# A three-layer interaction tower on one core: the gram in half tiles on two row groups, with four instead of five result banks for layer 1

## Chip, cores and metric

One core of one Trainium2 chip. The metric is the device time of one execution, in microseconds (us).

## What is computed

1,024 samples with 39 embeddings of 16 numbers each go through three interaction layers of 128 outputs, and the sums over the 16 numbers through a small network:

```python
def _cin_layer(X0, Xi, W, b):              # three times
    Wr = W.reshape(H, F0_, Fi)
    return jnp.einsum('hjk,bjd,bkd->bhd', Wr, X0, Xi) + b[None, :, None]
...
Xi = X0 = e                                # e: (1024, 39, 16), gathered from 39 tables
for W, b in Ws:
    Xi = _cin_layer(X0, Xi, W, b)
    res.append(Xi.sum(axis=2))
z = jnp.concatenate(res, axis=1)
h = jnp.concatenate([z, dense_ctx], axis=1)
h = jnp.maximum(h @ W_top1 + b_top1, 0.0)
h = jnp.maximum(h @ W_top2 + b_top2, 0.0)
y = h @ W_top3
```

Only the sum over d of the third layer is needed. So the kernel forms, for each sample b, the products sum over d of X0[b,j,d] X2[b,k,d] (the "gram"), and multiplies them by the third layer's weights.

## The kernel before

Work goes by **tiles** of 128 points (8 samples times 16 numbers), 128 tiles in all. Four tiles are a **chunk** (512 points, 32 chunks), 16 tiles a **block** of 128 samples (8 blocks). The instructions of every engine are written out by hand, each engine with its own loop over `n` (tile) and `s` (ten steps in a tile); semaphores join them. `u` is the tile's place in its block (0 to 15), `d` its place in its chunk (0 to 3). Numbers of steps in constants such as `S_GRAM`, `DIAG_AT` or `W2_AT` say at which step an engine does something besides layer 1.

- **Layer 1** is the bulk. At each step TensorE (PE) fills one result bank with three matmuls of 512 columns (L410 to L412; one step in ten has 384). The banks are a ring of `Y_BANKS` = 5: before step s it waits until the bank of five steps earlier has been read. ACT reads the banks of steps 1, 4, 6 and 9 (L580, into `prods`), DVE those of the other six (L708 to L713, into `acc`).
- **POOL** adds up the four `prods` of a tile (L321), folds them and adds `acc` (L325, L328), and writes the tile's layer-2 input x2t (L333). `prods` has one place for each of the four banks: ACT's first bank of tile n+1 waits until POOL's first addition for tile n is done. DVE's first bank of tile n+1 waits for L328 of tile n-1. Besides, POOL issues the gathers of embeddings (L304): three for each tile from place 11 of a block to place 7 of the next, none at places 8 to 10, and none after place 7 of block 6 (blocks count from 0).
- **Layer 0** of the next chunk: seven matmuls a chunk (L390, 117 rows), on products that DVE makes (L677). `transpose_x0` (L381) puts the next chunk's embeddings into bank `gr`, from where ACT copies them (L546).
- **The gram** (L421): at step 6 of tile n, PE multiplies the x2t of tile n-2 by a block-diagonal operand `diag`, 128 rows, 320 columns (8 samples times 40). ACT makes `diag` (L559, eight instructions a chunk) and moves each result from `gr` into `gram` (L590) at step 7. `gr` is one bank, shared with `transpose_x0`.
- **The tail of a block** runs during the next block: 39 matmuls on `gram` (L435, at places 2 to 5), then three small layers (L445 to L448, L456, L463). L448 has 16 rows, the dense input; all others in that loop have 128.

All matmuls but those of layer 1 are on plain 4-byte numbers, and each of them stands in the trace as two passes, each with a weight load (LDWEIGHTS, engine PEld) of its own; those of layer 1 are one pass each.

Of the kernel before, what the change touches and what calls it, by code (L numbers as in the profile page):

```python
# [11 lines left out]
P = 128  # L12
B = 1024
F = 39
# [24 lines left out]
Y_BANKS = 5  # L39
P_SLOTS = 3  # L40
X2_SLOTS = 3
# [32 lines left out]
def cin_tower(nc, dense_ctx, ids, tables, W_top1, b_top1, W_top2, b_top2, W_top3,  # L74
# [3 lines left out]
    with ctx:  # L78
# [10 lines left out]
        mask = sb("mask", [P, TB])  # L89
# [19 lines left out]
        diag = sb("diag", [P, 2, TPC, TB, JX])  # L109
# [28 lines left out]
        gr = pb("gr")  # L138
# [13 lines left out]
        setup_done = sem("setup_done")  # L152
        ids_loaded = sem("ids_loaded")
# [8 lines left out]
        gr_ready = sem("gr_ready")  # L162
        gr_read = sem("gr_read")
# [19 lines left out]
        def esc_use(q):  # L183

            return q + max(0, TPC * (q - 1) - 2) if q else 0

        def gram_use(n):

            return n + min(CHUNKS, (n + 2) // TPC + 2)
# [8 lines left out]
        def _(sp):  # L198
# [16 lines left out]
            def load_x0a(q):  # L215

                wait(sp, pairs_made, (q - 1) * T0)
                if q >= 2:
                    sp.wait_ge(gr_ready, esc_use(q - 2) + 1)
                sp.dma_start(x0a[:, q % 2, :], bass.AP(tensor=x0_dram.tensor, offset=x0_dram.offset + q * 512,  # L220
                                                       ap=[[ROW, F], [0, SPT], [1, 512]])).then_inc(a_loaded[q % 2], 16)
# [68 lines left out]
        def _(pool):  # L290
            pool.memset(y_sb[:, :], 0.0).then_inc(y_free, 16)
            pool.memset(ident[:, :], 0.0).then_inc(consts_done, 1)
            pool.memset(mask[:, :], 1.0).then_inc(consts_done, 1)
# [3 lines left out]
            pool.affine_select(out=mask[:, :], in_=mask[:, :], compare_op=ALU.is_ge, fill=0.0,  # L297
                               base=0, pattern=[[-D, TB]], channel_multiplier=1).then_inc(consts_done, 1)
            pool.wait_ge(consts_done, 4)
            pool.affine_select(out=mask[:, :], in_=mask[:, :], compare_op=ALU.is_ge, fill=0.0,  # L300
# [49 lines left out]
        def _(pe):  # L350
# [26 lines left out]
            def transpose_x0(q):  # L377
                wait(pe, gr_read, esc_use(q))
                pe.wait_ge(a_loaded[q % 2], 16 * (q // 2 + 1))
                for d in range(TPC):  # L380
                    ins = pe.matmul(gr[:, d * F:(d + 1) * F], lhsT=x0a[:, q % 2, d * P:(d + 1) * P],  # L381
                                    rhs=ident[0:PR, 0:SPT * (F - 1) + 1:SPT], start=True, stop=True)
                ins.then_inc(gr_ready, 1)
# [46 lines left out]
            def layer2(k, n):  # L430
                if n == 0:
                    pe.wait_ge(tl_done, tl_use(k, 1))
                    pe.wait_ge(gr_read, gram_use((k + 1) * TPB - 1) + 1)
# [81 lines left out]
        def _(act):  # L515
# [24 lines left out]
            def copy_e_sc(q):  # L540
                act.wait_ge(gr_ready, esc_use(q) + 1)
# [4 lines left out]
                act.activation(e_sc[:, q % 2, :, :], gr[:, 0:TPC * F].rearrange("p (t j) -> p t j", j=F), ACT.Copy)\  # L546
                    .then_inc(gr_read, 1)

            def note_e_sc(q):

                act.wait_ge(gr_read, esc_use(q) + 1)

            def diag_blocks(q, part):
                if part == 0:
                    note_e_sc(q)
                    if q >= 2:
                        act.wait_ge(gr_ready, gram_use(TPC * (q - 1) - 1) + 1)
                for b in range(part * TB // 2, (part + 1) * TB // 2):
# [60 lines left out]
            for n in range(TILES):  # L619
                q, d = divmod(n, TPC)  # L620
                i, u = divmod(n, TPB)
                for s in range(NB):
# [7 lines left out]
                    if s == S_GRAM + 1 and n >= 2:  # L630
                        read_gram(n - 2)
# [4 lines left out]
            read_gram(TILES - 2)  # L636
            read_gram(TILES - 1)
# [5 lines left out]
        def _(dve):  # L643
# [19 lines left out]
            dve.wait_ge(consts_done, 5)  # L663
            for n in range(2):
                ins = dve.tensor_copy(diag[:, n, :, :, F],
                                      mask[:, :].rearrange("p (o b) -> p o b", o=1).to_broadcast([P, TPC, TB]))
# [24 lines left out]
            def layer1_bank(n, s):  # L691
# [3 lines left out]
                if d == 0 and e == 0:  # L695
                    dve.wait_ge(gr_read, esc_use(q) + 1)
# [56 lines left out]
```

## Time and profile before

| | |
|---|---|
| median of 3 runs (lowest, highest) | 1376.45 us (1373.61, 1376.61) |
| the profiled execution | 1375.65 us |
| its span | 1373.9 us |
| busy: PE, POOL, DVE, ACT | 96%, 79%, 74%, 55% of the span |
| chain that ended last | PE 86%, POOL 7%, DVE 3% |

Times in the trace count from the span's start. A busy PE only says that matmuls are in it, since they are pipelined and their ends are modelled; so the text reads when one matmul starts after another, not how long each lasts.

### The profile page before, as it was taken

The page shows a single profiled execution, that of the slowest core. Times are in us where ns is not written, and L with a number is a line of the kernel's source. Part 1 is how long each engine was busy: PE and PEld are TensorE (multiplying, and loading weights), DVE is VectorE, ACT ScalarE, POOL GpSimd, SP SyncE. Part 2 cuts the span into 40 slices and gives each one's busy share as a digit, 9 for nine tenths or more (in the row PEclk, how much of TensorE's full clock was granted, in tenths as well). Part 3 has the DMA queues.
Part 4 walks back from the last instruction along what each step waited for, and adds up shares of the span by engine and source line. Part 5 has one row for each costly group of instructions (what it writes and reads, how often), then busy time and mean ns, then how long its engine had stood idle before and what let it go on. Part 6 is the DMA issues. An engine that isn't in the chain of part 4 may idle for free.

```text
span 1373.9 us, 21764 instructions
## 1 busy us (share of the span) xinstructions
PE 1313.0 (96%) x5941; PEld 1013.0 (74%) x5941; DVE 1022.7 (74%) x3266; ACT 754.1 (55%) x2593; POOL 1078.7 (79%) x1090
## 2 busy tenths in 40 slices
PE   2499999999999999999999999999999999999997
PEld 2367677877778777787778777787777877787786
DVE  2178798768887688768877688776887868876881
ACT  2155565456655466546655556555665556655672
POOL 7678888887888878888788878888788886654672
PEclk9699999999999999999999999999999999999999
DMA  9431311113111131213202131111312122021000
GB/s 267 87 110 49 62 59 49 49 38 79 52 53 46 30 79 45 67 52 49 61 25 73 45 78 49 58 41 29 79 53 66 45 25 84 30 71 43 1 1 1
DMA packets 119818, 78.26 MB, mean 57 GB/s; under 512 B 83192, under 2 KB 88832, under 8 KB 119440
## 3 DMA queue, kind: packets, MB, share of 16 engines
q1 hardware_dynamic: 109712, 74.30, 19.4%
q0 software_dynamic: 9984, 2.58, 2.0%
q8 instruction: 47, 0.77, 0.2%
q14 instruction: 75, 0.61, 0.1%
HBM read 72.97 MB, written 3.87 MB: 56 GB/s over the span
## 4 chain that ended last, share of the span: by engine, by line
PE 86%; POOL 7%; DVE 3%; issue 2%; ACT 1%; DMA 1%; SPq 0%; POOLq 0%; DVEq 0%; ACTq 0%
PE y L410 19%; PE y L412 19%; PE y L411 19%; PE l L390 13%; PE tl L435 5%; PE gr L421 5%; POOL e_land L304 5%; DVE acc L713 2%; PE gr L381 1%; POOL psum L321 1%; PE tl L456 1%; PE tl L448 1%; PE tl L445 1%; POOL total L328 1%; POOL psum L325 1%
## 5 line engine op out<-in xcount | busy, mean ns | idle before, releaser
L580 ACT ACTIVATE prods<-y,e_sc 128x128 f32<-128x128 f32 x2048 | 583.5, 372 | 532.1 <-PE y L412 400.0
L713 DVE SCALAR_TENSOR_TENSOR acc<-y,e_sc,acc 128x128 f32<-128x128 f32 x2688 | 738.3, 341 | 183.8 <-PE y L412 181.7
L410 PE MATMUL y<-w1hi,x1hi 128*128 128x512 f32 (+1 forms) x1280 | 594.5, 464 | 6.2 <-DVE acc L713 4.1
L412 PE MATMUL y<-w1hi,x1lo 128*128 128x512 f32 (+1 forms) x1280 | 494.6, 386 | 0.0
L411 PE MATMUL y<-w1lo,x1hi 128*128 128x512 f32 (+1 forms) x1280 | 494.5, 386 | 0.0
L321 POOL TENSOR_TENSOR psum<-psum,prods 128x512 f32<-128x512 f32 x256 | 349.2, 1364 | 126.7 <-ACT prods L580 102.7
L304 POOL DMA_INDIRECT e_land<-in_tbl,ids_sb x312 | 304.9, 977 | 88.6 <-issue 63.8
L410 PEld LDWEIGHTS y<-w1hi,x1hi 128*128 128x128 f32 x1280 | 240.9, 188 | 94.5 <-issue 22.0
L411 PEld LDWEIGHTS y<-w1lo,x1hi 128*128 128x128 f32 x1280 | 241.3, 189 | 76.2 <-issue 35.9
L412 PEld LDWEIGHTS y<-w1hi,x1lo 128*128 128x128 f32 x1280 | 240.2, 188 | 49.0
L390 PE MATMUL l<-pairs,w0t 117*128 117x512 f32 x448 | 230.6, 598 | 0.2 <-DVE pairs L677 0.2
L677 DVE TENSOR_TENSOR pairs<-x0a,x0s 117x512 f32<-117x512 f32 x224 | 201.2, 898 | 21.6 <-DMA x0s<-x_scratch 20.1
L321 POOL TENSOR_TENSOR psum<-prods 128x512 f32<-128x512 f32 x128 | 166.8, 1303 | 29.8 <-ACT prods L580 29.6
L328 POOL TENSOR_TENSOR total<-psum,acc 128x256 f32<-128x256 f32 x128 | 102.8, 803 | 10.0
L708 DVE SCALAR_TENSOR_TENSOR acc<-y,e_sc,b1rep 128x128 f32<-128x128 f32 x128 | 44.2, 345 | 80.2 <-POOL total L328 54.6
L325 POOL TENSOR_TENSOR psum<-psum 128x256 f32<-128x256 f32 x128 | 97.5, 762 | 4.7
L390 PEld LDWEIGHTS l<-pairs,w0t 117*128 117x128 f32 x448 | 85.3, 191 | 20.2 <-issue 3.8
L421 PE MATMUL gr<-diag,x2t 128*128 128x320 f32 x256 | 91.0, 437 | 5.8 <-POOL x2t L333 4.2
L435 PEld LDWEIGHTS tl<-gram,w2T 128*128 128x128 f32 x624 | 84.5, 194 | 13.3 <-issue 5.1
L559 ACT ACTIVATE diag<-e_sc,mask 128x156 f32<-128x156 f32 x256 | 88.3, 435 | 0.0
L435 PE MATMUL tl<-gram,w2T 128*128 128x128 f32 x624 | 86.2, 278 | 0.5 <-ACT dnT L596 0.5
L421 PEld LDWEIGHTS gr<-diag,x2t 128*128 128x128 f32 x256 | 47.7, 189 | 43.6 <-issue 33.1
(57 smaller groups left out, 520.6 us busy)
## 6 DMA issues: line engine op xcount, KB each, us to landing
x0s<-x_scratch SPq DMA_DIRECT2D x224, 234.0 KB
x0a<-x_scratch SPq DMA_DIRECT2D x32, 234.0 KB
e_land<-in_tbl,ids_sb POOLq DMA_INDIRECT x312, 2.4
gram<-in_L_rec_W SPq DMA_DIRECT2D x2, 2496.0 KB, 12.0
x_scratch<-e_land SPq DMA_DIRECT2D x32, 104.0 KB, 3.9
w2T<-in_L_rec_W SPq DMA_DIRECT2D x2, 760.5 KB, 7.9
wt<-in_W_top SPq DMA_DIRECT2D x1, 768.0 KB
w2T<-in_L_rec_W SPq DMA_DIRECT2D x2, 370.5 KB, 7.8
```

The costliest lines, as they stand in the source:

```text
L304: pool.indirect_dma_start(out=e_land[:, f, :], out_offset=None, in_=tables[f], in_offset=bass.IndirectOffsetOnAxis(ap=ids_sb[:, f:f + 1], ...
L321: pool.tensor_tensor(psum4[:, :], left, prods[:, e + 1, :], ALU.add).then_inc(prods_added, 1)
L328: pool.tensor_tensor(total[:, :], psum2[:, :], acc[:, n % 2, :, :].rearrange("p m h -> p (m h)"), ALU.add).then_inc(folded, 1)
L390: pe.matmul(l0[:, :], lhsT=w0t[:, t, :], rhs=pairs[:, m % P_SLOTS, :], start=(t == 0), stop=(t == T0 - 1)).then_inc(l0_mm, 1)
L410: pe.matmul(bank[:, 0:w], lhsT=hi, rhs=w1hi[:, cols], start=True, stop=False)
L411: pe.matmul(bank[:, 0:w], lhsT=hi, rhs=w1lo[:, cols], start=False, stop=False)
L412: pe.matmul(bank[:, 0:w], lhsT=lo, rhs=w1hi[:, cols], start=False, stop=True).then_inc(ready, 1)
L421: pe.matmul(gr[:, 0:TB * JX], lhsT=x2t[:, n % X2_SLOTS, :], rhs=diag[:, q % 2, d, :, :].rearrange("p b j -> p (b j)"), start=True, stop=Tr ...
L435: ins = pe.matmul(tl[:, 0:P], lhsT=w2T[:, j, :], rhs=gram[k % 2][:, j, :], start=(j == 0), stop=(j == F - 1))
L580: ins = act.activation(prods[:, e, j * H:(j + 1) * H], bank[:, j * H:(j + 1) * H], ACT.Copy, scale=e_sc[:, q % 2, d, k * JB + j:k * JB + j ...
L677: dve.tensor_tensor(pairs[:, m % P_SLOTS, :], x0a[:, q % 2, :], x0s[0:PR, t, :], ALU.mult)\
L713: ins = dve.scalar_tensor_tensor(a, yj, x, a, ALU.mult, ALU.add)
```

## The change

- The gram goes by **pairs of tiles**, at step 6 of odd tiles (pair m at tile 2m+3, the last pair after the loop). Each tile is cut into two halves of 64 rows: rows 0 to 63 into bank `gr0`, rows 64 to 127 into `gr1`, 160 columns each. In the order of the program: tile 2m first half, second half, tile 2m+1 first half, second half.
- `diag` has blocks for 4 samples a half instead of 8, made by four instead of eight ACT instructions a chunk. A smaller mask is made once from the old one.
- ACT reads a pair's two banks at step 7 of odd tiles, 320 numbers each, so as many instructions as before.
- The second `gr` bank is taken from layer 1: `Y_BANKS` is 4. x2t has 4 slots instead of 3.
- The shared counters `gr_ready`, `gr_read` become `esc_ready`, `esc_read` and `gram_ready`, `gram_read`.

```diff
-Y_BANKS = 5
+Y_BANKS = 4
 P_SLOTS = 3
-X2_SLOTS = 3
+X2_SLOTS = 4
+HB = TB // 2
+HP = P // 2
+PAIRS = TILES // 2
+PPB = TPB // 2
...
-        diag = sb("diag", [P, 2, TPC, TB, JX])
+        diag = sb("diag", [P, 2, TPC, HB, JX])
...
-        gr = pb("gr")
+        gr = [pb("gr0"), pb("gr1")]
...
-        def esc_use(q):
-            return q + max(0, TPC * (q - 1) - 2) if q else 0
-        def gram_use(n):
-            return n + min(CHUNKS, (n + 2) // TPC + 2)
+        def grams_before(q):
+            return max(0, 2 * q - 3)
+        def x0_before(m):
+            return min(CHUNKS, (2 * m + 3) // TPC + 2)
...
                 if n >= X2_SLOTS:
-                    pool.wait_ge(gr_ready, gram_use(n - X2_SLOTS) + 1)
+                    pool.wait_ge(gram_ready, (n - X2_SLOTS) // 2 + 1)
...
             def transpose_x0(q):
-                wait(pe, gr_read, esc_use(q))
+                wait(pe, esc_read, q)
+                wait(pe, gram_read, 2 * grams_before(q))
...
-            def gram_tile(n):
-                q, d = divmod(n, TPC)
-                pe.wait_ge(x2_ready, n + 1)
-                pe.wait_ge(diag_made, q + 1)
-                if n < 2 * TPC:
+            def gram_pair(m):
+                pe.wait_ge(x2_ready, 2 * m + 2)
+                pe.wait_ge(diag_made, 2 * m // TPC + 1)
+                if m < TPC:
                     pe.wait_ge(setup_done, 1)
-                pe.wait_ge(gr_read, gram_use(n))
-                pe.matmul(gr[:, 0:TB * JX], lhsT=x2t[:, n % X2_SLOTS, :],
-                          rhs=diag[:, q % 2, d, :, :].rearrange("p b j -> p (b j)"),
-                          start=True, stop=True).then_inc(gr_ready, 1)
+                wait(pe, gram_read, 2 * m)
+                pe.wait_ge(esc_read, x0_before(m))
+                for t in range(2):
+                    q, d = divmod(2 * m + t, TPC)
+                    for half in range(2):
+                        rows = slice(half * HP, (half + 1) * HP)
+                        ins = pe.matmul(gr[half][:, t * HB * JX:(t + 1) * HB * JX], lhsT=x2t[rows, (2 * m + t) % X2_SLOTS, :],
+                                        rhs=diag[rows, q % 2, d, :, :].rearrange("p b j -> p (b j)"), start=True, stop=True)
+                ins.then_inc(gram_ready, 1)
...
-                    if s == S_GRAM and n >= 2:
-                        gram_tile(n - 2)
+                    if s == S_GRAM and n >= 3 and n % 2:
+                        gram_pair((n - 3) // 2)
...
-            gram_tile(TILES - 2)
-            gram_tile(TILES - 1)
+            gram_pair(PAIRS - 1)
...
-                for b in range(part * TB // 2, (part + 1) * TB // 2):
+                for b in range(part * HB // 2, (part + 1) * HB // 2):
                     ins = act.activation(diag[:, q % 2, :, b, 0:F], e_sc[:, q % 2, :, :], ACT.Copy, scale=mask[:, b:b + 1])
...
-            def read_gram(n):
-                k, g = divmod(n, TPB)
-                act.wait_ge(gr_ready, gram_use(n) + 1)
+            def read_gram(m):
+                k, g = divmod(m, PPB)
+                act.wait_ge(gram_ready, m + 1)
...
-                act.activation(gram[k % 2][:, :, TB * g:TB * g + TB],
-                               gr[:, 0:TB * JX].rearrange("p (b j) -> p j b", j=JX), ACT.Copy).then_inc(gr_read, 1)
+                of = gram[k % 2][:, :, 2 * TB * g:2 * TB * (g + 1)].rearrange("p j (t s b) -> p s j t b", s=2, b=HB)
+                for half in range(2):
+                    act.activation(of[:, half], gr[half][:, 0:2 * HB * JX].rearrange("p (t b j) -> p j t b", b=HB, j=JX),
+                                   ACT.Copy).then_inc(gram_read, 1)
```

On PE before, around step 6 of an even tile (place 2 of a block; y0 to y4 are the result banks of layer 1, x3 counts equal rows, and brackets name the semaphores waited for):

```order
L410 MATMUL y0<-w1hi,x1hi 128x512 [waits macs]
L411 MATMUL y0<-w1lo,x1hi 128x512
L412 MATMUL y0<-w1hi,x1lo 128x512
L390 MATMUL l0<-pairs,w0t 128x512 [waits pairs_made]
L421 MATMUL gr<-diag,x2t 128x320 [waits gr_read,diag_made,x2_ready]
L435 MATMUL tl<-gram0,w2T 128x128 x3
L410 MATMUL y1<-w1hi,x1hi 128x512 [waits prods_ready]
```

On PE with the change, the same place (the lines are ten to fourteen further down: L420 to L422 are layer 1, L400 is layer 0, L449 the matmuls on `gram`):

```order
L420 MATMUL y1<-w1hi,x1hi 128x512 [waits prods_ready]
L421 MATMUL y1<-w1lo,x1hi 128x512
L422 MATMUL y1<-w1hi,x1lo 128x512
L400 MATMUL l0<-pairs,w0t 128x512 [waits pairs_made]
L449 MATMUL tl<-gram0,w2T 128x128 x3
L420 MATMUL y2<-w1hi,x1hi 128x512 [waits macs]
```

The gram is gone from the even tile. At step 5 the wait has moved: before, for the bank that DVE read five steps earlier (`macs`); now, for the one that ACT read four steps earlier (`prods_ready`).

On PE with the change, step 5 and 6 of the next, odd tile, where a single L421 stood before:

```order
L420 MATMUL y3<-w1hi,x1hi 128x512 [waits prods_ready]
L421 MATMUL y3<-w1lo,x1hi 128x512
L422 MATMUL y3<-w1hi,x1lo 128x512
L435 MATMUL gr0<-diag,x2t 128x160 [waits gram_read,esc_read,diag_made,x2_ready]
L435 MATMUL gr1<-diag,x2t 128x160
L435 MATMUL gr0<-diag,x2t 128x160
L435 MATMUL gr1<-diag,x2t 128x160
L420 MATMUL y0<-w1hi,x1hi 128x512 [waits macs]
```

Four matmuls of half the rows and half the columns, two passes each, now stand together between two banks of layer 1.

## Rows read from the trace of the kernel before

**Rows 1.** The page: busy time of each engine, and the chain that ended last.
```profile
PE 1313.0 (96%) x5941; PEld 1013.0 (74%) x5941; DVE 1022.7 (74%) x3266; ACT 754.1 (55%) x2593; POOL 1078.7 (79%) x1090
PE 86%; POOL 7%; DVE 3%; issue 2%; ACT 1%; DMA 1%; SPq 0%; POOLq 0%; DVEq 0%; ACTq 0%
```
**Rows 2.** Timeline of PE, place 2 of block 5: start, length, line, count.
```profile
894.37 1.02 PE L390 MATMUL l<-pairs,w0t 117*128 117x512 f32 x2
895.23 0.70 PE L421 MATMUL gr<-diag,x2t 128*128 128x320 f32 x2
895.76 0.83 PE L435 MATMUL tl<-gram,w2T 128*128 128x128 f32 x6
```
**Rows 3.** Timeline of weight loads (PEld) in the first top layer of a block.
```profile
291.54 0.30 PEld L445 LDWEIGHTS tl<-z0T,wt 128*128 128x128 f32 x2
291.76 0.30 PEld L446 LDWEIGHTS tl<-gram,wt 128*128 128x128 f32 x2
291.98 0.30 PEld L447 LDWEIGHTS tl<-z2T,wt 128*128 128x128 f32 x2
292.41 0.29 PEld L448 LDWEIGHTS tl<-dnT,wt1d 16*128 16x128 f32 x2
292.82 0.30 PEld L445 LDWEIGHTS tl<-z0T,wt 128*128 128x128 f32 x2
```
**Rows 4.** Timeline of POOL: first additions of two tiles in a row.
```profile
871.65 1.29 POOL L321 TENSOR_TENSOR psum<-prods 128x512 f32<-128x512 f32 x1
881.73 1.28 POOL L321 TENSOR_TENSOR psum<-prods 128x512 f32<-128x512 f32 x1
```
**Rows 5.** Waits, longest first: who for whom, us in total, times, longest.
```profile
ACT prods L580 <- POOL psum L321: 126.1, 50, 4.9
...
PE gr L421 <- POOL x2t L333: 4.2, 1, 4.2
...
PE gr L421 <- ACT e_sc L546: 1.7, 7, 0.3
```
**Rows 6.** Timeline of ACT, first layer-1 banks of places 0, 1 and 2, block 5.
```profile
873.06 1.14 ACT L580 ACTIVATE prods<-y,e_sc 128x128 f32<-128x128 f32 x4 [3.37 <-POOL psum L321]
...
883.11 1.14 ACT L580 ACTIVATE prods<-y,e_sc 128x128 f32<-128x128 f32 x4 [2.62 <-POOL psum L321]
...
893.94 2.17 ACT L580 ACTIVATE prods<-y,e_sc 128x128 f32<-128x128 f32 x8 [4.56 <-POOL psum L321]
```
**Rows 7.** Timeline of PE, the same tiles: steps 5 and 6 of each.
```profile
872.50 0.46 PE L410 MATMUL y<-w1hi,x1hi 128*128 128x512 f32 x1
...
873.26 1.02 PE L390 MATMUL l<-pairs,w0t 117*128 117x512 f32 x2
...
875.37 0.39 PE L411 MATMUL y<-w1lo,x1hi 128*128 128x512 f32 x1
...
883.03 0.39 PE L410 MATMUL y<-w1hi,x1hi 128*128 128x512 f32 x1
...
884.63 0.40 PE L411 MATMUL y<-w1lo,x1hi 128*128 128x512 f32 x1
...
893.67 0.40 PE L410 MATMUL y<-w1hi,x1hi 128*128 128x512 f32 x1
893.90 0.39 PE L411 MATMUL y<-w1lo,x1hi 128*128 128x512 f32 x1
```
**Rows 8.** Groups by line, shapes apart: count, busy us, mean ns, idle before.
```profile
L559 ACT ACTIVATE diag<-e_sc,mask 128x156 f32<-128x156 f32 x256 | 88.3, 435 | 0.0
...
L590 ACT ACTIVATE gram<-gr 128x320 f32<-128x320 f32 x128 | 58.5, 457 | 4.7 <-PE gr L421 4.7
```
**Rows 9.** Timelines of PE and ACT after the last tile.
```profile
1349.38 1.44 PE L421 MATMUL gr<-diag,x2t 128*128 128x320 f32 x2 [4.16 <-POOL x2t L333]
...
1350.85 0.44 ACT L590 ACTIVATE gram<-gr 128x320 f32<-128x320 f32 x1 [4.67 <-PE gr L421]
```

More of the change, by code:

```diff
@@ L88, in cin_tower @@
         ident = sb("ident", [P, P])
-        mask = sb("mask", [P, TB])
+        mask8 = sb("mask8", [P, TB])
+        mask = sb("mask", [P, HB])
         ids_sb = sb("ids_sb", [P, F], I32)
@@ L152, in cin_tower @@
         setup_done = sem("setup_done")
+        mask_made = sem("mask_made")
         ids_loaded = sem("ids_loaded")
@@ L161, in cin_tower @@
         x1_split = sem("x1_split")
-        gr_ready = sem("gr_ready")
-        gr_read = sem("gr_read")
+        esc_ready = sem("esc_ready")
+        esc_read = sem("esc_read")
+        gram_ready = sem("gram_ready")
+        gram_read = sem("gram_read")
         diag_made = sem("diag_made")
@@ L218, in load_x0a @@
                 if q >= 2:
-                    sp.wait_ge(gr_ready, esc_use(q - 2) + 1)
+                    sp.wait_ge(esc_ready, q - 1)
                 sp.dma_start(x0a[:, q % 2, :], bass.AP(tensor=x0_dram.tensor, offset=x0_dram.offset + q * 512,
@@ L292, in _ @@
             pool.memset(ident[:, :], 0.0).then_inc(consts_done, 1)
-            pool.memset(mask[:, :], 1.0).then_inc(consts_done, 1)
+            pool.memset(mask8[:, :], 1.0).then_inc(consts_done, 1)
             pool.wait_ge(consts_done, 2)
@@ L296, in _ @@
                                base=0, pattern=[[-1, P]], channel_multiplier=1).then_inc(consts_done, 1)
-            pool.affine_select(out=mask[:, :], in_=mask[:, :], compare_op=ALU.is_ge, fill=0.0,
+            pool.affine_select(out=mask8[:, :], in_=mask8[:, :], compare_op=ALU.is_ge, fill=0.0,
                                base=0, pattern=[[-D, TB]], channel_multiplier=1).then_inc(consts_done, 1)
             pool.wait_ge(consts_done, 4)
-            pool.affine_select(out=mask[:, :], in_=mask[:, :], compare_op=ALU.is_ge, fill=0.0,
+            pool.affine_select(out=mask8[:, :], in_=mask8[:, :], compare_op=ALU.is_ge, fill=0.0,
                                base=D - 1, pattern=[[D, TB]], channel_multiplier=-1).then_inc(consts_done, 1)
@@ L377, in transpose_x0 @@
             def transpose_x0(q):
-                wait(pe, gr_read, esc_use(q))
+                wait(pe, esc_read, q)
+                wait(pe, gram_read, 2 * grams_before(q))
                 pe.wait_ge(a_loaded[q % 2], 16 * (q // 2 + 1))
                 for d in range(TPC):
-                    ins = pe.matmul(gr[:, d * F:(d + 1) * F], lhsT=x0a[:, q % 2, d * P:(d + 1) * P],
+                    ins = pe.matmul(gr[0][:, d * F:(d + 1) * F], lhsT=x0a[:, q % 2, d * P:(d + 1) * P],
                                     rhs=ident[0:PR, 0:SPT * (F - 1) + 1:SPT], start=True, stop=True)
-                ins.then_inc(gr_ready, 1)
+                ins.then_inc(esc_ready, 1)
             def layer0(q, t):
@@ L432, in layer2 @@
                     pe.wait_ge(tl_done, tl_use(k, 1))
-                    pe.wait_ge(gr_read, gram_use((k + 1) * TPB - 1) + 1)
+                    pe.wait_ge(gram_read, 2 * (k + 1) * PPB)
                 for j in range(3 * n, 3 * n + 3):
@@ L540, in copy_e_sc @@
             def copy_e_sc(q):
-                act.wait_ge(gr_ready, esc_use(q) + 1)
+                act.wait_ge(esc_ready, q + 1)
                 wait(act, macs, (q - 1) * TPC * MACS)
@@ L545, in copy_e_sc @@
                 wait(act, diag_made, q - 1)
-                act.activation(e_sc[:, q % 2, :, :], gr[:, 0:TPC * F].rearrange("p (t j) -> p t j", j=F), ACT.Copy)\
-                    .then_inc(gr_read, 1)
+                act.activation(e_sc[:, q % 2, :, :], gr[0][:, 0:TPC * F].rearrange("p (t j) -> p t j", j=F), ACT.Copy)\
+                    .then_inc(esc_read, 1)
             def note_e_sc(q):
-                act.wait_ge(gr_read, esc_use(q) + 1)
+                act.wait_ge(esc_read, q + 1)
             def diag_blocks(q, part):
@@ L555, in diag_blocks @@
                     note_e_sc(q)
+                    if q == 0:
+                        act.wait_ge(mask_made, 1)
                     if q >= 2:
-                        act.wait_ge(gr_ready, gram_use(TPC * (q - 1) - 1) + 1)
-                for b in range(part * TB // 2, (part + 1) * TB // 2):
+                        act.wait_ge(gram_ready, 2 * (q - 1))
+                for b in range(part * HB // 2, (part + 1) * HB // 2):
                     ins = act.activation(diag[:, q % 2, :, b, 0:F], e_sc[:, q % 2, :, :], ACT.Copy, scale=mask[:, b:b + 1])
@@ L629, in _ @@
                         round_x1(q + 1)
-                    if s == S_GRAM + 1 and n >= 2:
-                        read_gram(n - 2)
+                    if s == S_GRAM + 1 and n >= 3 and n % 2:
+                        read_gram((n - 3) // 2)
                     if i >= 1:
@@ L635, in _ @@
                         layer1_bank(n, s)
-            read_gram(TILES - 2)
-            read_gram(TILES - 1)
+            read_gram(PAIRS - 1)
             for after in range(TPB):
@@ L663, in _ @@
             dve.wait_ge(consts_done, 5)
+            dve.tensor_tensor(mask[:, :], mask8[:, 0:HB], mask8[:, HB:TB], ALU.add).then_inc(mask_made, 1)
+            dve.wait_ge(mask_made, 1)
             for n in range(2):
                 ins = dve.tensor_copy(diag[:, n, :, :, F],
-                                      mask[:, :].rearrange("p (o b) -> p o b", o=1).to_broadcast([P, TPC, TB]))
+                                      mask[:, :].rearrange("p (o b) -> p o b", o=1).to_broadcast([P, TPC, HB]))
             ins.then_inc(setup_done, 1)
@@ L695, in layer1_bank @@
                 if d == 0 and e == 0:
-                    dve.wait_ge(gr_read, esc_use(q) + 1)
+                    dve.wait_ge(esc_read, q + 1)
                 dve.wait_ge(yd_ready, n * ND1 + e + 1)
```

## The prediction

> **What bounds the kernel now.** Look first at the busy shares and the chain [rows 1]: PE stands in it with 86% of the span, and its busy digits are full from the first chunk to the last. So what is saved or added on PE counts one for one, wherever nothing else holds PE up. Then ask what else does. Rows on waits [rows 5] say: PE waits for almost nobody, but ACT waits 126.1 us for POOL, in 50 pieces. Those pieces sit where POOL issues gathers: there two tiles' first additions lie 871.65 to 881.73 apart, 10.08 us [rows 4], about the length of a PE tile there, and POOL's chain of additions, gathers and folds fills it. In these **POOL-paced stretches** ACT's first bank of a tile cannot be read before POOL lets it [rows 6], and PE stays ahead only as far as its ring of banks reaches. There are seven: from place 11 of blocks 0 to 5 into the next block, and the start of the first block. Last look at the gram's own place on PE [rows 2]. There the change works on both: the passes, and the ring.
>
> **The passes.** Two gram passes take from 895.23 to 895.76, 0.53 us, and two layer-0 passes from 894.37 to 895.23, 0.86 us [rows 2]. So a pair of tiles costs 4 passes, 1.06 us, now. A pass costs 0.265 us for 320 columns and 0.43 us for 512, 0.86 ns a column; one of 160 columns then costs 0.13 us. The pair becomes 8 such passes, 1.04 us, if they follow one another. Nothing is saved unless passes on rows 0 to 63 run together with passes on rows 64 to 127. No row of this trace shows passes on different rows running together, so I bound it from both sides, with two more prices.
>
> *Weight loads.* Each pass brings one, and loads follow each other no faster than 0.11 us: L446 to L447 is 0.22 us for two [rows 3]. Eight need 0.88 us, against four now.
>
> *Change of shape.* L448 has 16 rows where its neighbours have 128. From L447's loads to L448's is 0.43 us, from L448's to L445's 0.41 us, where 0.22 us is usual [rows 3]: the first load on the other shape waits until the pass before has left the array, and is not hidden any more. That is 0.21 and 0.19 us, 0.40 us for going there and back. The gram's halves of 64 rows stand between matmuls of 128 rows, so each pair would pay it once. Bounds: 0 (a change to 64 rows costs nothing, unlike one to 16) and 0.40 us; I take 0.40, as those are the only rows with fewer than 117 rows. The Trainium skill, TensorEngine Tiling (Array Packing), Key Properties, speaks of any change, of 64 rows too: changing the tiling mode, not just the tile, drains TensorE. By it a pair pays the 0.40 us; by the lower bound a pair would be that much cheaper (rivals D and E). No row here shows it for 64 rows.
>
> *Together or not.* I take matmuls as starting in program order, with loads in line at 0.11 us. Call the halves of a tile a and b, two passes each. First stream of a at 0; the second must wait for the first (same rows), 0.13; b's first load ends at 0.22 and b starts beside a's second pass; b's second at 0.35; the next tile's a at 0.44, 0.57; b at 0.66, 0.79; end at 0.92. So a pair takes 0.92 + 0.40 = 1.32 us instead of 1.06: **+0.26 us**. With no overlap it is 1.04 + 0.40 = 1.44, +0.38. With overlap complete, loads too, five slots of 0.13 remain: 0.65 + 0.40 = 1.05, no change.
>
> **The ring.** With four banks step s waits for the bank of step s-4. I read this off one stretch, places 0 to 2 of block 5 [rows 6, 7], because ACT's starts there are set by POOL and do not move with PE. Other stretches show the same pattern.
> - Place 0: ACT has read bank 1 at 873.06 + 1.14 = 874.20. Before, step 6 needed that; now step 5, which stood at 872.50. With 0.05 us allowed for the semaphore it starts at 874.25, 1.75 us later. Its own three matmuls (0.70) and layer 0 (0.86) follow; the gram is no longer there. Step 6 starts at 875.81. Before, it really started 0.23 us before its second matmul (875.37, L411), at 875.14. PE is 0.67 us late and owes one gram.
> - Place 1: step 5 would come at 883.03 + 0.67 = 883.70, but ACT has read bank 1 only at 883.11 + 1.14, so 884.30. Then 0.70 and the pair's 1.32: step 6 at 886.32, where it stood at 884.63 - 0.23 = 884.40. PE is 1.92 us late, no gram owed.
> - Place 2: 893.67 + 1.92 = 895.59; bank 1 was read at 893.94 + 1.14 = 895.08. No wait.
>
> So a stretch costs **1.92 us**, and its three pairs (at places 13, 15 and 1) are in it: the first two only use up time in which PE would have waited. Bounds of a stretch: 0.78, if only the three pairs' own 0.26 us counted, and about 2.7, if the waits didn't take in the first two pairs' +0.52.
>
> **What costs nothing.** Half the `diag` blocks: 128 instructions of ACT fewer, 44 of its 88.3 us [rows 8]. ACT is idle 45% of the span and in the stretches waits for POOL, so that neither gains nor loses. Reading a pair's two banks: as many reads of 0.457 us as before [rows 8], now two in a row at odd tiles, ahead of ACT's last bank; the halved `diag` at place 1 makes up for it where ACT is late. If that cover failed, 0.46 us could fall on the stretch. The gram's waits: an odd tile still uses an x2t of two tiles back, for which PE waited once, at the end [rows 5]; an even tile's x2t gets a tile more. The 1.7 us of waits for e_sc [rows 5] go, since even tiles have no gram; the walk above has it. POOL's slot for x2t is free a tile before it is needed. SP's load of x0a waits for the same transposes by another counter. The extra mask instruction on DVE and ACT's wait for it lie in the set-up, under loads.
>
> **The end.** Before, the gram of the last tile but one was read while x2t of the last was made; now both wait. Two passes and the way to ACT's read took 1349.38 to 1350.85, 1.47 us instead of some 0.5 [rows 9]: passes there are about half as fast. A pair's 0.92 us at that pace is 1.84, some 0.9 more than before, and a second read adds 0.44: 1.3 us, up to 1.9 with more of the loads exposed. I take 1.5.
>
> **The sum.** 64 pairs less 3 in each of 7 stretches leave 43: 43 x 0.26 = 11.2. Stretches 7 x 1.92 = 13.4. End 1.5. Together +26.1 us on the profiled 1375.65, which lies 0.8 below the median of the runs: **1402 us** on the median's scale. What a measurement can tell from no change is about 0.3%, 4.1 us.
>
> **Rivals.**
> - *No overlap* (B). For it: passes on the same rows never overlap here, and loads are no bound with 0.13 us a pass. 43 x 0.38 + 7 x 2.04 + 1.6 = 32.2: 1409 us.
> - *Complete overlap, but the change of shape is paid* (C). Against it: loads stand in line in every row. 0 + 7 x 1.66 + 1.2 = 12.8: 1389 us.
> - *The change of shape costs nothing, overlap is partial or none* (D). Pairs 0.92 to 1.04, so -0.14 to -0.02 each; 43 of them -6.0 to -0.9, stretches 7 x 1.52 to 1.64, end 1: +5.6 to +11.7, 1382 to 1388 us. Against it: L448.
> - *Other side: halves run fully together and the change is free* (E). A pair takes 0.65 us, -0.41. In a stretch the gain is lost, since place 2 still waits until 895.13 (1.46 us late). 43 x -0.41 + 7 x 1.46 + 0.7 = -6.7: 1370 us. It decides from a pair under about 0.8 us on, where 43 pairs pay for the ring. The Trainium skill, TensorE: Matmul & The Clock Gate, Part 3 (Packing small matmuls), has the rule that speaks for it: matmuls on different row groups run concurrently, starting some 4 ns apart; no run here shows that, and it does not say what 4-byte numbers with two loads a half do.
> - *Each change from one half to the other pays too* (F): three more of 0.20 us a pair on top of B. 43 x 0.98 + 7 x 2.64 + 2.2 = 62.8: 1439 us. For it: it is a change of place in the array; against it: the shape stays the same.
> - *The change doesn't do what it says*: it does; the order shows four half matmuls on two banks, and only whether they share time is open, which B is.
>
> **How the numbers follow.** My case 0.43, B 0.18, C 0.10, D 0.12, E 0.11, F 0.06. The likeliest gives 1402. C to B, with D, fill 1382 to 1409; the ring's bounds (7 x 1.1 down in D, a few up in B) widen that to 1380 and 1412, which leaves out E and F, 0.17. Faster by over 0.3% is E less a small part: 0.10. Within: that part and the low end of D and C with a cheaper ring, 0.05. Slower: the rest, 0.85.
>
> **What would show it.** Right: in the timeline the first weight load of a pair starts some 0.3 us after the layer-1 matmul ahead of it (0.23 us of streaming and 0.1 us until the array is empty), not beside it; eight loads some 0.11 us apart; from the pair's first pass to the next bank about 1.3 us; step 5 at place 0 waiting for ACT, and PE's idle time before L420 by `prods` grown from nearly nothing to some 10 us; blocks about 3.2 us longer (5 x 0.26 + 1.92). Wrong: a first load right behind the layer-1 matmul (D or E), passes of gr0 and gr1 starting together (C or E), a pair over 1.8 us (F), or no waits at step 5 (then the ring is free, and my case falls to about 1395: 43 x 0.26, 7 x 0.78 and the end).

## The result, and the profile after

The changed kernel takes **1385.68 us** (median of four runs, 1385.10 to 1386.75); the kernel before, run beside it, 1375.50 us. The ratio is **1.0076**, with a 95% interval of 1.0059 to 1.0094: slower by some 10 us, where 26 were forecast. The profiled execution took 1386.13 us with a span of 1384.4 us, against 1375.65 and 1373.9 before.

The page after: busy time of each engine, and the chain that ended last, to be held against [rows 1].

```profile
PE 1310.5 (95%) x6197; PEld 997.4 (72%) x6197; DVE 1028.0 (74%) x3267; ACT 719.1 (52%) x2465; POOL 1075.2 (78%) x1090
PE 80%; POOL 11%; DVE 3%; issue 3%; ACT 2%; DMA 1%; POOLq 0%; SPq 0%; ACTq 0%; DVEq 0%
```

PE got 256 more instructions and is busy for 2.5 us *less*, yet the span is 10.5 us longer, and PE's share of the chain fell from 86% to 80% while POOL's rose from 7% to 11%. So something other than the passes must have lost. Two places show what.

**The pair.** Timelines of PE and then of its weight loads around one pair of tiles (start, length, line, count):

```profile
507.89 0.40 PE L422 MATMUL y<-w1hi,x1lo 128*128 128x512 f32 x1
508.22 0.81 PE L435 MATMUL gr<-diag,x2t 64*128 64x160 f32 x8
508.96 0.50 PE L420 MATMUL y<-w1hi,x1hi 128*128 128x512 f32 x1
509.30 0.39 PE L421 MATMUL y<-w1lo,x1hi 128*128 128x512 f32 x1
```

```profile
507.67 0.19 PEld L422 LDWEIGHTS y<-w1hi,x1lo 128*128 128x128 f32 x1
508.22 0.57 PEld L435 LDWEIGHTS gr<-diag,x2t 64*128 64x128 f32 x8 [0.36 <-POOL x2t L342]
508.96 0.19 PEld L420 LDWEIGHTS y<-w1hi,x1hi 128*128 128x128 f32 x1 [0.17 <-issue]
```

Layer-1 matmuls start 0.23 us apart. From L422 to the L421 behind the pair are 1.41 us; less two such spacings of 0.23, the pair costs **0.95 us**, against 1.06 for four full passes [rows 2], or 1.09 by the same reckoning. The first load stands 0.33 us behind L422's start, as forecast for a change of shape; a load that needs no such change starts with the matmul ahead of it (L422's, at 507.67, with L421). The pair's 0.95 us hold only four times 0.136 us for eight matmuls, and 0.41 us besides. The tile `gr` in a window of only 20 ns, 508.21 to 508.23, says why:

```profile
L435 PE MATMUL gr<-diag,x2t x2: 400/400/401, 508.2 to 508.2; 64*128 64x160 f32 x2
```

Two of them are already running. The start times of all eight in the trace's records, in ns from 508 us:

```
matmuls       219 226   459 466   595 602   731 738
weight loads  218 224   326 333   461 468   597 603
```

They go in four couples, the two of a couple 7 ns apart, the couples 0.136 us apart after a first gap of 0.24. Loads go in couples too, 6 to 7 ns apart. The other 0.41 us stand at the two ends: the first load comes 0.10 later than matmuls follow each other here (0.23), the first gap is 0.10 longer, and L420 and the L421 behind it come 0.10 and 0.11 late. The Trainium skill, TensorE: Matmul & The Clock Gate, Part 3 (Packing small matmuls), has matmuls on different row groups run concurrently, starting some 4 ns apart. The trace agrees that they do; the distance here is 7 ns.

**The ring.** Waits, longest first, in total us, times and longest us; between are others:

```profile
ACT prods L595 <- POOL psum L330: 93.7, 46, 4.5
...
PEld y L420 <- ACT prods L595: 24.0, 23, 1.2
DVE acc L726 <- POOL total L337: 23.7, 22, 2.5
...
PE y L420 <- ACT prods L595: 13.6, 20, 0.8
```

PE waits for `prods` 20 times, 13.6 us, where it did once for 0.3. Before a bank is filled it is the weight load of its first matmul that waits (PEld), and these loads did wait for `prods` before, too, though a third as long:

```profile
PEld y L410 <- ACT prods L580: 7.8, 24, 0.8
```

ACT waits less for POOL than in [rows 5], which fits PE being later. Where PE waits, in block 5's places 0 and 1, timeline of PE:

```profile
881.00 0.50 PE L420 MATMUL y<-w1hi,x1hi 128*128 128x512 f32 x1 [0.79 <-ACT prods L595]
...
891.41 0.50 PE L420 MATMUL y<-w1hi,x1hi 128*128 128x512 f32 x1 [0.71 <-ACT prods L595]
```

and ACT's first banks of the same tiles, which answer to [rows 6]:

```profile
879.81 1.14 ACT L595 ACTIVATE prods<-y,e_sc 128x128 f32<-128x128 f32 x4 [3.13 <-POOL psum L330]
...
890.22 1.14 ACT L595 ACTIVATE prods<-y,e_sc 128x128 f32<-128x128 f32 x4 [2.85 <-POOL psum L330]
```

879.81 + 1.14 = 880.95, and step 5 starts at 881.00; 890.22 + 1.14 = 891.36, and 891.41. Both are the predicted wait, with the 0.05 us allowed for the semaphore.

**The end.** PE and ACT after the last tile, which answer to [rows 9]:

```profile
1357.91 1.44 PE L435 MATMUL gr<-diag,x2t 64*128 64x160 f32 x8 [4.70 <-POOL x2t L342]
...
1359.39 0.77 ACT L607 ACTIVATE gram<-gr 128x320 f32<-128x320 f32 x2 [5.00 <-PE gr L435]
```

From the first pass to ACT's read are 1.48 us for the pair, where a single tile took 1.47: the pair costs nothing more here. The second read makes the work behind it 0.3 us later. The remaining 1.6 us lie in the 78 passes on `gram` (PE, before and with the change):

```profile
1351.49 10.31 PE L435 MATMUL tl<-gram,w2T 128*128 128x128 f32 x78 [0.46 <-ACT dnT L596]
1360.34 11.91 PE L449 MATMUL tl<-gram,w2T 128*128 128x128 f32 x78 [0.69 <-ACT dnT L613]
```

The granted clock of TensorE shows where they come from. Each row has a window, its length, PE's busy time (instructions), the granted share of the clock, the share of DMA and GB/s; 0.50 is the lower of the two levels, 1.2 GHz, and 1.00 the upper, 2.4 GHz. First the kernel before, then with the change:

```profile
1347.50:1354.30 6.80, 4.46 (x16) 0.50 0.00 0
1356.40:1366.50 10.10, 7.91 (x38) 0.50 0.00 0
```

In both kernels the clock fell while PE stood waiting for the last x2t; with the change it stayed down for 10.2 us instead of 6.8. It did so in a_again, the same kernel run once more, too. Whether the change lengthens it isn't shown.

**Where the 10.5 us lie.** For each tile I took how late its first layer-1 matmul is against the same tile of before. Outside the POOL-paced stretches a tile at an even place, which has no gram now, is 0.53 us shorter and one at an odd place, which has two, 0.43 longer: -0.10 a pair. From place 12 to place 2 of the next block PE loses 1.81 to 1.86 us five times and 2.44 once.

| | forecast | measured |
|---|---|---|
| 43 pairs outside the stretches | +11.2 | -4.3 (40 counted, -3.97; three more at that price) |
| 7 stretches, with 3 pairs each | +13.4 | +13.7 (six: 11.6; first block, to place 12: +1.76, plus the 0.3 that three pairs in it gain, counted above) |
| end | +1.5 | +1.9 (last bank 8.53 late, the span 10.46) |
| set-up | 0 | -0.9 |
| sum | +26.1 | +10.4 |

The set-up's 0.9 us is no gain of the change: in a_again, the same kernel, it is 0.3. Of the 0.9 us 0.55 lie in the first chunk's 14 layer-0 passes (8.12 us instead of 8.67), during which the clock rose, at 66.0 us with the change and at 67.5 before.

The stretch that lost 2.44 us is that of block 4. Two things are special there. POOL's first gather of place 0 stands 1.61 us for no wait that the profile shows, and it did so before the change as well, up to 704.49:

```profile
709.35 0.96 POOL L313 DMA_INDIRECT e_land<-in_tbl,ids_sb  x1 [1.61 <-issue]
```

With the change, PE's waits behind it (1.67 us for DVE and 0.79 for ACT) are followed by 3.4 us at the lower clock, from 718.0 to 721.4, where its matmuls start 0.43 us apart instead of 0.23:

```profile
718.10:721.40 3.30, 3.30 (x7) 0.50 0.01 1
```

It is the clock that makes the stretch dear: a_again and, among the experiments below, e4_half_major, in which it fell there too, lose 2.44 us; in e2_same_rows, with the same delay of POOL, the clock held, and this stretch loses 2.4 us where its others lose 2.6.

### The profile page after: what moved, and what is told of

Same layout as the page of the kernel before. It is cut to its first block, busy times and chain, and to the rows that moved or that the text cites. A ratio compares the mean times of both kernels' runs of the same rounds, so it can differ in the third digit from the quotient of the medians.

```text
span 1384.4 us, 22141 instructions
## 1 busy us (share of the span) xinstructions
PE 1310.5 (95%) x6197; PEld 997.4 (72%) x6197; DVE 1028.0 (74%) x3267; ACT 719.1 (52%) x2465; POOL 1075.2 (78%) x1090
## 4 chain that ended last, share of the span: by engine, by line
PE 80%; POOL 11%; DVE 3%; issue 3%; ACT 2%; DMA 1%; POOLq 0%; SPq 0%; ACTq 0%; DVEq 0%
PE y L420 19%; PE y L421 18%; PE y L422 17%; PE l L400 12%; POOL e_land L313 6%; PE tl L449 5%; PE gr L435 3%; DVE acc L731 2%; POOL psum L330 2%; PE gr L391 1%; POOL total L337 1%; ACT prods L595 1%; POOL psum L334 1%; PE tl L470 1%; PE tl L462 1%
## 5 line engine op out<-in xcount | busy, mean ns | idle before, releaser
L731 DVE SCALAR_TENSOR_TENSOR acc<-y,e_sc,acc 128x128 f32<-128x128 f32 x2688 | 745.9, 343 | 212.1 <-PE y L422 210.4
L420 PE MATMUL y<-w1hi,x1hi 128*128 128x512 f32 (+1 forms) x1280 | 599.2, 468 | 19.3 <-ACT prods L595 13.6
L421 PE MATMUL y<-w1lo,x1hi 128*128 128x512 f32 (+1 forms) x1280 | 496.0, 387 | 0.0
L422 PE MATMUL y<-w1hi,x1lo 128*128 128x512 f32 (+1 forms) x1280 | 494.9, 387 | 0.0
L330 POOL TENSOR_TENSOR psum<-psum,prods 128x512 f32<-128x512 f32 x256 | 341.8, 1335 | 138.6 <-ACT prods L595 115.8
L420 PEld LDWEIGHTS y<-w1hi,x1hi 128*128 128x128 f32 x1280 | 240.9, 188 | 132.2 <-issue 45.3
L421 PEld LDWEIGHTS y<-w1lo,x1hi 128*128 128x128 f32 x1280 | 241.6, 189 | 79.0 <-issue 47.4
L422 PEld LDWEIGHTS y<-w1hi,x1lo 128*128 128x128 f32 x1280 | 240.6, 188 | 49.0
L400 PE MATMUL l<-pairs,w0t 117*128 117x512 f32 x448 | 230.9, 598 | 0.1
L695 DVE TENSOR_TENSOR pairs<-x0a,x0s 117x512 f32<-117x512 f32 x224 | 197.4, 881 | 22.1 <-DMA x0s<-x_scratch 22.1
L400 PEld LDWEIGHTS l<-pairs,w0t 117*128 117x128 f32 x448 | 85.3, 192 | 19.6 <-issue 2.3
L449 PEld LDWEIGHTS tl<-gram,w2T 128*128 128x128 f32 x624 | 86.0, 197 | 14.1 <-issue 7.9
L449 PE MATMUL tl<-gram,w2T 128*128 128x128 f32 x624 | 88.1, 282 | 0.7 <-ACT dnT L613 0.7
L342 POOL TENSOR_TENSOR x2t<-total 128x128 f32<-128x128 f32 x128 | 62.3, 487 | 10.0
L435 PE MATMUL gr<-diag,x2t 64*128 64x160 f32 x512 | 52.7, 325 | 4.7 <-POOL x2t L342 4.7
L435 PEld LDWEIGHTS gr<-diag,x2t 64*128 64x128 f32 x512 | 37.1, 188 | 27.8 <-issue 19.4
```

What stands on the lines that cost most here:

```text
L330: pool.tensor_tensor(psum4[:, :], left, prods[:, e + 1, :], ALU.add).then_inc(prods_added, 1)
L400: pe.matmul(l0[:, :], lhsT=w0t[:, t, :], rhs=pairs[:, m % P_SLOTS, :], start=(t == 0), stop=(t == T0 - 1)).then_inc(l0_mm, 1)
L420: pe.matmul(bank[:, 0:w], lhsT=hi, rhs=w1hi[:, cols], start=True, stop=False)
L421: pe.matmul(bank[:, 0:w], lhsT=hi, rhs=w1lo[:, cols], start=False, stop=False)
L422: pe.matmul(bank[:, 0:w], lhsT=lo, rhs=w1hi[:, cols], start=False, stop=True).then_inc(ready, 1)
L435: ins = pe.matmul(gr[half][:, t * HB * JX:(t + 1) * HB * JX], lhsT=x2t[rows, (2 * m + t) % X2_SLOTS, :], rhs=diag[rows, q % 2, d, :, :].re ...
```

## The experiments

The theory after the result: halves on different row groups run together, loads too; the change of shape is paid once a pair; and the ring of four costs because POOL holds ACT. All ratios are to the kernel before on the same chip.

**Rows.** Two kernels take the halves off their two row groups, in two ways.

```diff
-                        rows = slice(half * HP, (half + 1) * HP)
+                        rows = slice(0, HP)
```

That is e2_same_rows, both halves on rows 0 to 63. e3_full_rows has all 128 rows for each half:

```diff
-                        rows = slice(half * HP, (half + 1) * HP)
+                        rows = slice(0, P)
```

> The changed kernel with both halves of the gram on rows 0 to 63 (so the second half's points are left out of the gram and the first half's counted twice). Theory 1 (halves on different rows stream wholly together, loads too, and each pair pays some 0.41 us for going to 64 rows and back): now the eight passes of 0.136 us follow one another, a pair takes 1.09 + 0.41 = 1.50 us, 0.55 us more than in the changed kernel; 64 x 0.55 less what the first two pairs of a stretch lose in waits, about +28 us, 1410 to 1420 us. Rival (the change of shape costs nothing, halves overlap only in part, and 0.95 us is that): 1.09 us a pair, +0.14 us, about +8 us, 1390 to 1396 us.

> The changed kernel with each of the four gram matmuls on all 128 rows of its tile, 160 columns (so each half's bank also counts the other half's points): no change of shape, no second row group. Theory 1: eight passes of 0.136 us in line, 1.09 us a pair, +0.14 us against the changed kernel, about +8 us, 1390 to 1396 us, and first weight loads of a pair are hidden behind the layer-1 matmul ahead of it. Rival: the same 1.09 us, the same time. It is the difference to the run with both halves on rows 0 to 63 that tells them apart: about 20 us by theory 1 (the change of shape, 0.41 us a pair), none by the rival.

Measured: e2_same_rows 1415.94 us, ratio 1.0285 (1.0267 to 1.0302); e3_full_rows 1395.07 us, 1.0131 (1.0114 to 1.0148). Timeline of PE around a pair, with both halves on rows 0 to 63:

```profile
516.33 0.40 PE L422 MATMUL y<-w1hi,x1lo 128*128 128x512 f32 x1
516.65 1.35 PE L435 MATMUL gr<-diag,x2t 64*128 64x160 f32 x8
517.93 0.50 PE L420 MATMUL y<-w1hi,x1hi 128*128 128x512 f32 x1
518.27 0.40 PE L421 MATMUL y<-w1lo,x1hi 128*128 128x512 f32 x1
```

and with all 128 rows:

```profile
510.59 0.40 PE L422 MATMUL y<-w1hi,x1lo 128*128 128x512 f32 x1
510.82 1.25 PE L435 MATMUL gr<-diag,x2t 128*128 128x160 f32 x8
511.80 0.50 PE L420 MATMUL y<-w1hi,x1hi 128*128 128x512 f32 x1
512.14 0.39 PE L421 MATMUL y<-w1lo,x1hi 128*128 128x512 f32 x1
```

By the same reckoning a pair is 1.94 - 0.46 = 1.48 us and 1.55 - 0.46 = 1.09 us. On the same rows the eight matmuls start one after the other, 0.136 us apart: 0.53 us more than on two row groups, and the couples are gone. So different rows are what brings them together. With 128 rows the first matmul stands 0.23 us behind L422, its load hidden, and the pair is 0.39 us shorter than with 64: that is the change of shape alone. On the whole kernel it is worth 1415.94 - 1395.07 = 20.9 us. The Trainium skill, TensorEngine Tiling (Array Packing), Key Properties, says that changing the tiling mode drains TensorE; these two runs agree, with 0.39 us there and back for 64 rows.

**Order of the halves.**

```diff
-                for t in range(2):
-                    q, d = divmod(2 * m + t, TPC)
-                    for half in range(2):
+                for half in range(2):
+                    for t in range(2):
+                        q, d = divmod(2 * m + t, TPC)
```

> The changed kernel with the four gram matmuls in another order: both tiles' first halves, then both tiles' second halves. If matmuls start in the program's order (and a half's two passes are one step of that order): first, wait, then the second tile's first half together with the first tile's second half, then the last: six slots of 0.136 us instead of four, pair 1.22 us, +0.27 us, about +14 us, 1396 to 1403 us. Rival (the two row groups go their own way, each in its own order): four slots as now, 1384 to 1388 us.

Measured: 1388.30 us, 1.0085 (1.0068 to 1.0102). Timeline of PE:

```profile
509.12 0.40 PE L422 MATMUL y<-w1hi,x1lo 128*128 128x512 f32 x1
509.45 0.82 PE L435 MATMUL gr<-diag,x2t 64*128 64x160 f32 x8
510.20 0.50 PE L420 MATMUL y<-w1hi,x1hi 128*128 128x512 f32 x1
510.53 0.39 PE L421 MATMUL y<-w1lo,x1hi 128*128 128x512 f32 x1
```

The time is 0.3 us above the rival's range, and not in the first theory's. Again the pair takes 1.41 - 0.46 = 0.95 us, in four couples, 14 ns apart now instead of 7. With both tiles' first halves ahead in the program, a start in program order would have put the second halves behind them. It did not, so that theory, on which the prediction also stood, falls: each row group takes its own matmuls as they come.

**Four banks alone**, on the kernel before.

```diff
-Y_BANKS = 5
+Y_BANKS = 4
```

> The kernel before with four result banks for layer 1 and nothing else changed; bank gr stays one, gram by whole tiles. Theory 1 (the pairs got a little cheaper, 0.95 us where 1.06 us were, and the missing bank costs about as read off the rows): place 0 lets step 5 wait until 874.25, place 2 until 895.13, which is 1.46 us later than before; seven stretches, +10.2 us, about 1386 us, and at places 0 to 2 PE waits for ACT's prods at step 5. Rival (the ring is nearly free, and what the change lost lies in the gram itself, its changes of shape and ACT's reads two in a row): under +3 us, 1376 to 1379 us.

Measured: 1398.16 us, 1.0146 (1.0120 to 1.0171), some 21.6 us: both expectations fell, and on the same side. The four runs lie far apart, 1392.91 us at a mean granted clock of 0.987, then 1397.46 (0.983), 1398.85 (0.982) and 1400.26 (0.980), so part of the 21.6 us is clock; the first lost 16.3. Timeline of PE in block 5:

```profile
886.97 0.50 PE L410 MATMUL y<-w1hi,x1hi 128*128 128x512 f32 x1 [0.51 <-DVE acc L713]
888.74 0.50 PE L410 MATMUL y<-w1hi,x1hi 128*128 128x512 f32 x1 [0.80 <-ACT prods L580]
899.30 0.50 PE L410 MATMUL y<-w1hi,x1hi 128*128 128x512 f32 x1 [0.32 <-ACT prods L580]
```

The waits are those of the changed kernel. Block by block it loses 2.3 us four times (2.48 the dearest), with 1.3 to 1.4 us at place 0, 0.3 at place 1 and 0.40 at place 13, where step 2 waits for a bank that DVE reads; the prediction's walk had none there. Less what three pairs gain (0.3), the changed kernel's stretches lose 2.1 to 2.2 us, nearly as much. In the other two blocks, 4 and 6, it loses 3.8 and 3.25 us, 3.5 and 2.9 at place 0. There the clock fell:

```profile
721.40:728.10 6.70, 6.24 (x11) 0.50 0.01 1
883.00:894.00 11.00, 9.69 (x43) 1.00 0.03 3
1052.50:1055.80 3.30, 3.21 (x6) 0.50 0.00 0
```

The middle row is place 0 of block 5, shown above. PE's waits in block 6 were the same as there (0.54 and 0.81 us, for 0.51 and 0.80), yet the clock fell in one and not in the other; what decides that isn't shown. At the start and the end another 1.25 and 2.4 us came; at the start the clock rose at 69.4 us instead of 67.5.

**Taking the holds away.** By the theory the ring is dear because ACT may not write `prods` until POOL has added the tile before. e5_prods_twice gives each of two tiles its own `prods`, in the changed kernel; e7_prods_twice_acc_thrice gives DVE a third `acc` as well.

```diff
-        prods = sb("prods", [P, NA, JB * H])
+        prods = sb("prods", [P, 2 * NA, JB * H])
...
-                wait(act, prods_added, (n - 1) * (NA - 1) + max(e, 1))
+                if n >= 2:
+                    wait(act, prods_added, (n - 2) * (NA - 1) + max(e, 1))
```

ACT and POOL index it by n % 2 * NA + e. e7_prods_twice_acc_thrice has besides, with acc indexed by n % 3:

```diff
-        acc = sb("acc", [P, 2, 2, H])
+        acc = sb("acc", [P, 3, 2, H])
...
-                    wait(dve, folded, 2 * (n - 1))
+                    wait(dve, folded, 2 * (n - 2))
```

> The changed kernel, with prods for two tiles (eight places) in place of one, so that ACT's first bank of a tile no longer waits for POOL's first addition of the tile before. Theory (the four banks cost time because POOL, full in the stretches with gathers, holds ACT's read of bank 1 through prods, and step 5 on PE now needs that bank): the waits at step 5 go, DVE's hold on bank 0 (step 4) stays, 0.1 to 0.7 us a tile; 7 stretches lose some 1.5 us each, about 10 us, 1376 to 1380 us. Rival (the ring is short for the banks' own reading time, whatever POOL does): no change, 1385 to 1388 us.

> As the run with prods for two tiles, and acc for three tiles instead of two, so that DVE's first bank of a tile no longer waits for POOL's total of two tiles before. Theory: PE waits for nobody in the stretches any more; what is left against the kernel before is 64 pairs at -0.11 us and the end's +1.9, and its own small waits at places 0 and 1 are gone as well: 1362 to 1370 us, faster than both kernels. Rival (four banks are short anyway): above 1376 us.

> The changed kernel once more, beside the others on one chip: 1384 to 1389 us.

Measured on one chip: the change again 1386.95 us, 1.0087 (1.0070 to 1.0104); e5_prods_twice 1380.76 us, 1.0039 (1.0024 to 1.0053), 6.2 us less than the change and just above what was expected; e7_prods_twice_acc_thrice **1364.01 us, 0.9925 (0.9908 to 0.9942)**, faster than both kernels. In e5_prods_twice no wait of ACT for POOL is left, and the hold has moved to DVE; its waits:

```profile
DVE acc L727 <- POOL total L337: 63.5, 33, 2.8
...
PEld y L420 <- DVE acc L732: 43.0, 96, 2.1
```

With `acc` for three tiles that one goes as well. In e7_prods_twice_acc_thrice's waits no engine that reads banks waits for POOL, and PE does not wait for `prods`:

```profile
ACT prods L596 <- PE y L422: 532.7, 465, 6.2
...
PEld y L420 <- DVE acc L732: 16.4, 73, 0.5
```

and PE's share of its chain is up at 93%:

```profile
PE 93%; POOL 4%; issue 1%; DMA 1%; DVE 1%; ACT 0%; SPq 0%; POOLq 0%; DVEq 0%
```

Not every wait for POOL is gone. At the gram PE now waits for x2t four times, 10.3 us, where it did once, for 4.7: twice in the first block, once in block 4 and once at the end.

Tile by tile against the changed kernel, what is won lies wholly in the stretches: in the ordinary ones 0.4 us at place 15, 1.6 at place 0 and 0.9 to 1.0 at place 1, and nothing from place 2 to 14 but some 0.05.

**The same additions to the kernel before**, with five banks and with four: what is the change worth when POOL holds nobody?

e9_before_prods_acc has the two diffs above, in the kernel before; e10_before_prods_acc_four has besides

```diff
-Y_BANKS = 5
+Y_BANKS = 4
```

and e7_again is e7 once more, beside it.

> The kernel before with the same two additions (prods for two tiles, acc for three), five banks, gram by whole tiles. Theory: only its own waits in the stretches go, about 1 us each, 1367 to 1372 us; the difference to the changed kernel with the same additions is then the gram's own gain without the ring's price, some 5 us (64 x 0.11 less the end). Rival (the halves gain nothing on PE): no difference between the two.

> The kernel before with prods for two tiles, acc for three, and four result banks; gram by whole tiles. Theory (four banks cost time only through POOL's hold on ACT's and DVE's first banks, by way of prods and acc): the same as with five banks and the two additions, 1369 us, at most 2 us more, where four banks alone cost 21.6 us. Rival (four banks also cost where POOL holds nobody): 5 us more or above.

> The changed kernel with prods for two tiles and acc for three once more, beside the run with whole tiles and four banks on one chip. By the theory it is the faster one by the pairs' gain, some 5 to 6 us: 1364 us. Rival (the gain over the kernel before is all the two additions'): no difference.

Measured: e9_before_prods_acc 1369.04 us, 0.9958 (0.9941 to 0.9974), on the chip of e7_prods_twice_acc_thrice, which is 5.0 us faster: the change pays once the holds are gone. e10_before_prods_acc_four 1373.20 us, 0.9979 (0.9969 to 0.9988), and beside it e7_again 1365.78 us, 0.9928 (0.9909 to 0.9948). These two differ by 7.4 us with the same ring; 64 pairs at 0.95 instead of 1.06 us are 7.0. That they agree so well is partly chance: to the last bank the two traces differ by 9.1 us, since e10_before_prods_acc_four also loses the 0.4 us at place 13, and e7 doesn't. The price of four banks without holds fell between what the two expectations said: tile by tile against e9_before_prods_acc PE loses some 0.5 us a block, 0.4 of it at place 13, 4.5 us to the last bank. In e1_four_banks, with the holds, it was 20.8, some of it clock; by whole runs, each against the kernel before on its chip, four banks cost 4.2 us without the holds, and 16.3 with them in the run whose clock stayed highest. So most of the ring's price is POOL's hold, passed on by ACT and DVE.

## Why the prediction was right or wrong

**The passes: wrong, and this step makes nearly the whole error.** It is "Together or not": matmuls were taken to start in program order, with loads in line at 0.11 us, which gave 0.92 us of passes and 1.32 a pair, +0.26. The runs showed couples, loads included: 4 x 0.136 = 0.54, and 0.41 for the change of shape, 0.95 a pair, -0.11 against 1.06. Over 43 pairs that is -4.3 for +11.2, 15.5 us of the 15.7 between forecast and result. That the kernel came out slower, as forecast, is the ring's doing: the term for the passes had the wrong sign. The 0.11 us of L446 and L447 [rows 3] is a distance of loads on the same 128 rows, and I carried it over to loads on different rows, of which there was no row. e4_half_major shows that the program's order doesn't hold them either, and e2_same_rows what the overlap is worth: there the halves do follow each other, 0.53 us more a pair.

**Change of shape: right.** 0.40 was taken from L448 with its 16 rows; 64 rows cost 0.39 to 0.41, shown by the 0.41 us in the pair's own records and by e2_same_rows against e3_full_rows. Over those two kernels it is worth 20.9 us, twice what the change lost.

**The ring: right in place and sum, in part by luck, as two errors nearly cancel.** Less the 6.81 us by which place 12 is late, step 5 started at 874.19 and 884.60, for 874.25 and 884.30 forecast. The second is 0.30 later, because ACT's first bank of place 1 moved too: 890.22 - 6.81 = 883.41 for 883.11. That ACT's starts do not move with PE was the assumption, and it was a little off. From there 884.60 + 0.70 + 0.95 = 886.25 for step 6, 1.85 late, where 886.32 and 1.92 were forecast: +0.30 by ACT and -0.37 by the pair. One wait wasn't in the walk at all, step 5 of place 15, seen here on PE with the read that frees its bank on ACT:

```profile
870.85 0.50 PE L420 MATMUL y<-w1hi,x1hi 128*128 128x512 f32 x1 [0.16 <-ACT prods L595]
...
869.66 1.14 ACT L595 ACTIVATE prods<-y,e_sc 128x128 f32<-128x128 f32 x4 [1.94 <-POOL psum L330]
```

869.66 + 1.14 + 0.05 = 870.85. It costs 0.4 us, which place 0's longer wait takes in. And "PE waits for almost nobody" left out the weight loads, which waited 18.5 us for DVE and 7.8 for ACT: e9_before_prods_acc shows that the holds cost the kernel before some 7 us already.

**The end: right by luck**, 1.9 for 1.5. The forecast's larger term, 0.9 us for a slower pair, measured nothing (1.48 us for 1.47); the second read was 0.3 for 0.44; the other 1.6 us are the lower clock that lasted longer, which wasn't forecast. **The halved `diag` and ACT's reads: right**, `diag` fell from 88.3 to 48.2 us of ACT's time, and ACT's first banks in the stretches still wait for POOL.

**The rivals.** What happened is rival C, complete overlap with the change of shape paid, priced at 1389: its pair of 1.05 was 0.10 too dear, as it had five slots where four couples do. D had a time that fits as well, 1382 to 1388, by another way (no change of shape), which the 0.33 us and e2_same_rows against e3_full_rows exclude. B is what e2_same_rows builds. E had the overlap right, but not the free change of shape: it needed a pair under 0.8 us, and a pair takes 0.95. F's price for each change between halves finds no room in that.

**What stays open.** When the clock falls isn't settled: it did after waits of PE, but not after all that were as long. Of the 2.3 us that four banks alone lose in an ordinary block, 1.65 stand at places 0 and 1, near the 1.46 expected, and 0.40 at place 13; the rest wasn't followed up. A ring of five beside two gram banks wasn't tried, as all eight banks are in use.

## What to carry to other kernels

Half matmuls on two row groups do run side by side, but switching to them from full ones is paid there and back per group of them (0.4 us here, the better part of what the overlap saves), so it should pay to put many behind one switch, which wasn't tried. A result bank taken from a ring cost 4.2 us where no slow engine held its readers and 16 to 22 us where one did: look for the stretch where the bank's reader itself waits, walk it bank by bank, and read the waits of the weight loads with those of the matmuls. Better still, lift that hold: a second `prods` and a third `acc` turned +0.8% into -0.75% with the change, and gave -0.4% without it. And before explaining why one stretch is dearer than its neighbours, look at its granted clock.

## What the hardware showed that was not expected

Weight loads for different row groups run side by side, 6 to 7 ns apart, one couple for each 0.11 to 0.136 us, where loads on the same rows stand one behind the other (e2_same_rows). Each row group takes its matmuls in its own order: with the halves' order in the program turned round, the pair took the same 0.95 us, with 14 ns between the two of a couple instead of 7. Going from 128 rows to 64 and back cost 0.39 to 0.41 us. And in the midst of dense matmuls, at waits of PE of 0.5 to 1.8 us, the granted clock fell to 1.2 GHz: for 3.4 us in block 4 with the change, and for 6.8 and 3.4 us in blocks 4 and 6 with four banks alone.
